# Warm-up matmuls on a ramp, a first slice loaded and split in quarters, and a hold in SyncE's load queue

## What was changed

Fifteen matmuls (WARM) on a ramp of numbers, which GpSimd writes with an iota into two tiles of h_stack, go ahead of the first group; their output lies in a bank that is begun anew later. The first slice of X1 and of Y1 is loaded as two quarters each (128 KB), those of X1 by SyncE, those of Y1 by ScalarE's queue, and is split by quarters. SyncE issues slice 1, waits for the second quarter of X1 and issues the other loads only then. TensorE takes the first slice in the order in which its quarters are split. At the end of the first group four high·low matmuls go ahead of the wait for the low part of A; in the queues of ScalarE and VectorE the first half of X of group 1 goes ahead of A of group 0. GpSimd makes the row numbers of the first gather with one instruction in place of two.

```diff
+WARM = 15
...
             sp.dma_start(ids_sb[:], ids).then_inc(ids_in, DMA)
-            for k in range(GC):
+            for c in range(2):
+                sp.dma_start(raw["X1"][:, 0, 0, c * SUB:(c + 1) * SUB], quarters[0, c]).then_inc(x_quarter_in[c], DMA)
+            load_first(1)
+            sp.wait_ge(x_quarter_in[1], DMA)
+            for k in range(2, GC):
                 load_first(k)
...
+            nc.gpsimd.iota(h_stack[:, 0:2], pattern=[[31847, 16], [-17321, 16]], base=-3000001,
+                           channel_multiplier=104729,
+                           allow_small_or_imprecise_dtypes=True).then_inc(warm_filled, 1)
             gp.wait_ge(ids_in, DMA)
 
-            nc.gpsimd.tensor_tensor(rows_sb[:], ids_sb[:, 0], ids_sb[:, 1], ALU.mult).then_inc(rows_ready, 1)
+            nc.gpsimd.tensor_scalar(rows_sb[:, 0:TILES], ids_sb[:, 0, 0:TILES], float(P), ids_sb[:, 2, 0:1],
+                                    ALU.mult, ALU.add).then_inc(rows_ready, 1)
             gp.wait_ge(rows_ready, 1)
-            nc.gpsimd.tensor_tensor(rows_sb[:], rows_sb[:], ids_sb[:, 2], ALU.add).then_inc(rows_ready, 1)
-            gp.wait_ge(rows_ready, 2)
             gather_a(0)
+            nc.gpsimd.tensor_scalar(rows_sb[:, TILES:], ids_sb[:, 0, TILES:], ids_sb[:, 1, TILES:TILES + 1],
+                                    ids_sb[:, 2, TILES:TILES + 1], ALU.mult, ALU.add).then_inc(rows_ready, 1)
...
-            act.wait_ge(warm_cleared, 1)
+            for c in range(2):
+                act.dma_start(raw["Y1"][:, 0, 0, c * SUB:(c + 1) * SUB], quarters[1, c]).then_inc(w_quarter_in[c], DMA)
+            act.wait_ge(warm_filled, 1)
             nc.scalar.activation(act_probe[:], h_stack[0:1, 0, 0:2].bitcast(f32), COPY)
-            for k in range(GC):
+            def x_quarter_high(c):
+                n = slice(c * SUB, (c + 1) * SUB)
+                act.wait_ge(x_quarter_in[c], DMA)
+                nc.scalar.activation(x_hi[:, 0, 0, n], raw["X1"][:, 0, 0, n],
+                                     COPY).then_inc((x_quarter_hi, x_hi_done)[c], 1)
...
+            x_quarter_high(0)
+            w_quarter_high(0)
+            w_quarter_high(1)
+            x_quarter_high(1)
+            for k in range(1, GC):
                 act.wait_ge(first_in["X1", k], DMA)
                 x_high(0, k, 1)
                 act.wait_ge(first_in["Y1", k], DMA)
                 w_high(0, k, 1)
+            act.wait_ge(half_in["X1", 0], DMA)
+            x_high(1, 0, 2)
             a_high(0)
...
-            nc.vector.memset(h_stack[:, 0:2].bitcast(f32), 0.0).then_inc(warm_cleared, 1)
...
+            x_quarter_low(0)
+            w_quarter_low(0)
+            w_quarter_low(1)
+            x_quarter_low(1)
+            for k in range(1, GC):
                 dve.wait_ge(x_hi_done, k + 1)
                 x_low(0, k, 1)
                 dve.wait_ge(w_hi_done, k + 1)
                 w_low(0, k, 1)
+            split_x(1, 0)
             a_low(0)
...
-                for k in range(GC):
+                for x_part in range(2):
+                    pair = (2 * x_part, 2 * x_part + 1)
+                    pe.wait_ge((x_quarter_hi, x_hi_done)[x_part], 1)
+                    for c in range(2):
+                        pe.wait_ge((w_quarter_hi, w_hi_done)[c], 1)
+                        for r in pair:
+                            plain(r, 0, c, "hh")
+                    for c in range(2):
+                        pe.wait_ge((w_quarter_lo, w_lo_done)[c], 1)
+                        for r in pair:
+                            plain(r, 0, c, "hl")
+                    pe.wait_ge((x_quarter_lo, x_lo_done)[x_part], 1)
+                    for c in range(2):
+                        for r in pair:
+                            plain(r, 0, c, "lh")
+                for k in range(1, GC):
...
+                for r in range(RT):
+                    high_low(0, r, GC - 1, r // 2)
                 pe.wait_ge(a_lo_done, 2)
                 for r in range(RT):
-                    wide(0, r, GC - 1, r // 2, False, False)
+                    high_high(0, r, GC - 1, r // 2, False)
+                    low_high(0, r, GC - 1, r // 2, False)
...
+            pe.wait_ge(warm_filled, 1)
+            for _ in range(WARM):
+                nc.tensor.matmul(acc[:, 7, 0:2 * P], h_stack[:, 0], h_stack[:, 0:2], start=True, stop=True)
             first_group()
```

More of the change, by code:

```diff
@@ L153, in product_of, with lora_kernel @@
     return PRODUCTS[n // RT // GROUPS_OF]
-def lora_kernel(nc, xT, wT, first_slices, second_halves, a_rows, b_rows, ids, row_mask, out):
+def lora_kernel(nc, xT, wT, quarters, first_slices, second_halves, a_rows, b_rows, ids, row_mask, out):
     f32, f32r, i32 = mybir.dt.float32, mybir.dt.float32r, mybir.dt.int32
@@ L193, in lora_kernel @@
         acc = ctx.enter_context(nc.psum_tensor("acc", [P, 8, BANK], f32))
-        first_in = {(name, k): sem(f"first_in_{name}_{k}") for name in ("X1", "Y1") for k in range(GC)}
+        first_in = {(name, k): sem(f"first_in_{name}_{k}") for name in ("X1", "Y1") for k in range(1, GC)}
         half_in = {(name, h): sem(f"half_in_{name}_{h}") for name in ("X1", "Y1") for h in range(2)}
@@ L202, in lora_kernel @@
         rows_ready = sem("rows_ready")
-        warm_cleared = sem("warm_cleared")
+        warm_filled = sem("warm_filled")
+        x_quarter_in = [sem(f"x_quarter_in{c}") for c in range(2)]
+        w_quarter_in = [sem(f"w_quarter_in{c}") for c in range(2)]
+        x_quarter_hi = sem("x_quarter_hi")
+        w_quarter_hi = sem("w_quarter_hi")
+        x_quarter_lo = sem("x_quarter_lo")
+        w_quarter_lo = sem("w_quarter_lo")
         cols_cleared = sem("cols_cleared")
@@ L275, in load_first @@
                 for n, name in enumerate(("X1", "Y1")):
-                    sp.dma_start(raw[name][:, 0, k], first_slices[k, n]).then_inc(first_in[name, k], DMA)
+                    sp.dma_start(raw[name][:, 0, k], first_slices[k - 1, n]).then_inc(first_in[name, k], DMA)
             def store_last(c):
@@ L365, in _ @@
                 gp.wait_ge(half_in[name, 1], DMA)
+            gp.wait_ge(rows_ready, 2)
             gather_b(0)
@@ L416, in split_half @@
                 for x_h in x_halves(g, h):
-                    wait_operand(product, "X", q, x_h)
-                    x_high(g, 2 * x_h, 2)
-                if h == 0 and product in H_PRODUCTS:
+                    if (g, x_h) != (1, 0):
+                        wait_operand(product, "X", q, x_h)
+                        x_high(g, 2 * x_h, 2)
+                if h == 0 and g != 1 and product in H_PRODUCTS:
                     a_high(g)
@@ L423, in split_half @@
                     w_high(g, 2 * w_h, 2)
+                if h == 0 and g == 1:
+                    a_high(g)
             def keep_p1(r):
@@ L454, in b_high, with w_quarter_high @@
                 nc.scalar.activation(b_stack[:], b_raw[:], COPY, scale=mask_sb[:, 0:1]).then_inc(b_hi_done, 1)
-            act.wait_ge(warm_cleared, 1)
+            for c in range(2):
+                act.dma_start(raw["Y1"][:, 0, 0, c * SUB:(c + 1) * SUB], quarters[1, c]).then_inc(w_quarter_in[c], DMA)
+            act.wait_ge(warm_filled, 1)
             nc.scalar.activation(act_probe[:], h_stack[0:1, 0, 0:2].bitcast(f32), COPY)
-            for k in range(GC):
+            def x_quarter_high(c):
[3 more added lines that the diff above has]
+                                     COPY).then_inc((x_quarter_hi, x_hi_done)[c], 1)
+            def w_quarter_high(c):
+                act.wait_ge(w_quarter_in[c], DMA)
+                nc.scalar.activation(w_hi[:, 0, 0, c, AC:AC + SUB], raw["Y1"][:, 0, 0, c * SUB:(c + 1) * SUB],
+                                     COPY).then_inc((w_quarter_hi, w_hi_done)[c], 1)
+            x_quarter_high(0)
[3 more added lines that the diff above has]
+            for k in range(1, GC):
                 act.wait_ge(first_in["X1", k], DMA)
@@ L608, in _, with x_quarter_low, w_quarter_low @@
                 nc.vector.memset(h_cols[:, s, ones].bitcast(f32), 1.0).then_inc(cols_cleared, 1)
-            for k in range(GC):
+            def x_quarter_low(c):
+                n = slice(c * SUB, (c + 1) * SUB)
+                dve.wait_ge((x_quarter_hi, x_hi_done)[c], 1)
+                nc.vector.tensor_tensor(x_lo[:, 0, 0, n], raw["X1"][:, 0, 0, n], x_hi[:, 0, 0, n],
+                                        ALU.subtract).then_inc((x_quarter_lo, x_lo_done)[c], 1)
+            def w_quarter_low(c):
+                n = slice(c * SUB, (c + 1) * SUB)
+                dve.wait_ge((w_quarter_hi, w_hi_done)[c], 1)
+                nc.vector.tensor_tensor(w_lo[:, 0, 0, n], raw["Y1"][:, 0, 0, n], w_hi[:, 0, 0, c, AC:AC + SUB],
+                                        ALU.subtract).then_inc((w_quarter_lo, w_lo_done)[c], 1)
+            x_quarter_low(0)
[3 more added lines that the diff above has]
+            for k in range(1, GC):
                 dve.wait_ge(x_hi_done, k + 1)
@@ L638, in _ @@
```

(14 more changed lines are left out.)

## The program it belongs to

```python
# x: (32, 128, 2048) f32; base_weight: (2048, 2048); 32 adapters of rank 16; ids: (32,)
def _L0_cond_ref(x, adapter_ids, base_weight, base_bias, lora_A_w, lora_B_w):
    result = jnp.einsum('bsd,od->bso', x, base_weight) + base_bias
    A = lora_A_w[adapter_ids]
    Bw = lora_B_w[adapter_ids]
    h = jnp.einsum('bsd,brd->bsr', x, A)
    lora_out = jnp.einsum('bsr,bor->bso', h, Bw)
    result = result + lora_out
    return result.astype(x.dtype)
x = x + _L0_cond_ref(x, itok_B_6_15, ...)
```

## The kernel as it stood

| | |
|---|---|
| median of 3 runs | 182.93 us (182.07 to 183.13) |
| the profiled execution's own time | 181.92 us |
| its span on the slowest core | 180.4 us (cores 178.7 to 180.4) |
| TensorE (PE) busy | 169.4 us, 94% |
| VectorE (DVE) busy | 134.0 us, 74% |
| ScalarE (ACT) busy | 76.6 us, 42% |
| GpSimd (POOL) busy | 20.2 us, 11% |
| DMA | 30.63 MB, mean 170 GB/s |

### Its profile

One profiled execution on the slowest core, in us unless ns is written; L12 is line 12 of the kernel. 1 busy time (PEld: TensorE's weight loads), 2 busy tenths in 40 slices (PEclk: granted clock), 3 DMA queues, 4 the chain that ended last, 5 costly groups with the idle time before them and its releaser, 6 DMA issues.

```text
span 180.4 us, 3265 instructions; the slowest of 8 cores (178.7 to 180.4 us)
## 1 busy us (share of the span) xinstructions
PE 169.4 (94%) x1137; PEld 157.6 (87%) x1137; DVE 134.0 (74%) x190; ACT 76.6 (42%) x110; POOL 20.2 (11%) x25
## 2 busy tenths in 40 slices
PE   0199999999999999999999999999999999999994
PEld 0199999999999999999999998888888888889883
DVE  1354945365969999999999894899999699993131
ACT  3444752357324691593805315728070350730000
POOL 1830274000040000002400000000140000000000
PEclk9999999999999999999999999999999999999999
DMA  4989999999999548900402997000040011431113
GB/s 67 267 288 341 341 329 301 299 332 335 349 356 330 219 145 203 385 25 0 116 4 76 265 300 294 0 0 0 2 120 0 0 58 58 182 113 57 58 60 116
DMA packets 8095, 30.63 MB, mean 170 GB/s; under 512 B 1296, under 2 KB 1552, under 8 KB 5776
## 3 DMA queue, kind: packets, MB, share of 16 engines
q1 hardware_dynamic: 7056, 27.29, 46.6%
q0 software_dynamic: 1024, 3.15, 6.0%
HBM read 26.23 MB, written 4.19 MB: 169 GB/s over the span
## 4 chain that ended last, share of the span: by engine, by line
PE 88%; DVE 3%; DMA 3%; issue 2%; ACT 1%; SPq 0%; DVEq 0%; ACTq 0%
PE acc L673 14%; PE acc L685 14%; PE acc L677 13%; PE acc L705 11%; PE acc L707 11%; PE acc L706 11%; PE acc L760 7%; DMA raw_Y<-first_slices 3%; PE acc L700 1%; PE acc L697 1%; PE acc L698 1%; PE acc L723 1%; PE acc L726 1%; PE acc L769 1%; DVE raw_X L523 1%
## 5 line engine op out<-in xcount | busy, mean ns | idle before, releaser
L673 PE MATMUL acc<-w_hi,x_hi 128*128 128x288 f32 (+1 forms) x228 | 66.3, 291 | 0.0
L685 PE MATMUL acc<-w_hi,x_lo 128*128 128x272 f32 (+1 forms) x228 | 64.8, 284 | 0.0
L677 PE MATMUL acc<-w_lo,x_hi 128*128 128x256 f32 x228 | 63.9, 280 | 0.0
L391 ACT ACTIVATE x_hi<-raw_X 128x1024 fp32r<-128x1024 f32 (+1 forms) x30 | 29.9, 1000 | 45.3 <-PE acc L707 25.0
L486 DVE TENSOR_TENSOR x_lo<-raw_X,x_hi 128x1024 fp32r<-128x1024 f32 (+1 forms) x30 | 34.3, 1151 | 15.5 <-ACT x_hi L391 15.4
L673 PEld LDWEIGHTS acc<-w_hi,x_hi 128*128 128x128 f32 x228 | 43.0, 189 | 0.0
L677 PEld LDWEIGHTS acc<-w_lo,x_hi 128*128 128x128 f32 x228 | 42.9, 188 | 0.0
L685 PEld LDWEIGHTS acc<-w_hi,x_lo 128*128 128x128 f32 x228 | 42.9, 188 | 0.0
L491 DVE TENSOR_TENSOR w_lo<-raw_Y,w_hi 128x1024 fp32r<-128x1024 f32 (+1 forms) x30 | 34.4, 1151 | 9.2 <-ACT w_hi L395 9.2
L705 PE MATMUL acc<-w_hi,x_hi 128*128 128x512 f32 x88 | 34.7, 394 | 0.0
L707 PE MATMUL acc<-w_hi,x_lo 128*128 128x512 f32 x88 | 34.5, 392 | 0.0
(11 more groups left out here) (56 smaller groups left out, 124.4 us busy)
## 6 DMA issues: line engine op xcount, KB each, us to landing
raw_X<-xT SPq DMA_DIRECT2D x10, 1024.0 KB, 22.3
raw_Y<-wT SPq DMA_DIRECT2D x8, 1024.0 KB, 17.6
out<-stage SPq DMA_DIRECT2D x15, 256.0 KB, 2.3
raw_X<-first_slices SPq DMA_DIRECT2D x4, 256.0 KB, 6.6
raw_Y<-first_slices SPq DMA_DIRECT2D x4, 256.0 KB, 6.9
raw_X<-second_halves SPq DMA_DIRECT2D x2, 512.0 KB, 11.3
raw_Y<-second_halves SPq DMA_DIRECT2D x2, 512.0 KB, 12.2
out<-stage SPq DMA_DIRECT2D x2, 128.0 KB, 1.7
```

What stands on the lines that cost most here:

```text
L391: nc.scalar.activation(x_hi[:, g % 2, k:k + n], what, COPY).then_inc(x_hi_done, 1)
L673: nc.tensor.matmul(acc[:, 2 * r + c, n], x_hi[:, g % 2, k, r * P:(r + 1) * P], w_hi[:, g % 2, k, c, n], start=first, stop=False, skip_grou ...
L677: nc.tensor.matmul(acc[:, 2 * r + c, AC:AC + SUB], x_hi[:, g % 2, k, r * P:(r + 1) * P], w_lo[:, g % 2, k, c * SUB:(c + 1) * SUB], start=F ...
L685: return nc.tensor.matmul(acc[:, 2 * r + c, n], x_lo[:, g % 2, k, r * P:(r + 1) * P], w_hi[:, g % 2, k, c, n], start=False, stop=last, ski ...
```

## Measured

New time over old: 1.0263, so slower.

The changed kernel took 187.57 us (median of 4 runs, 186.64 to 187.96) against 182.65 us for the kernel before beside it: a ratio of 1.0263, interval 1.021 to 1.0316. It is 4.9 us slower; the range ended at 182.8 us. The profiled execution took 187.87 us with a span of 186.1 us.

What follows compares the result with a forecast made beforehand. TensorE, busy 94% of the span, was taken as the bound. Start terms of 2.21 and some 2 us made 4.2, about 3 after the first group, cut by later waits to a 1.6 us gain: 181.3 us, range 179.6 to 182.8.

Steps and rivals of the forecast that it cites:

- A first matmul near 6 us, some 2 us earlier: Start of the first slice: smaller first loads let TensorE's first matmul, then at 8.22 us, start some 2 us earlier.
- 2.21 us of slow start, moved by the warm-ups to a time when TensorE idles: First slice's 24 matmuls took 5.06 us, the next slice's 2.85; warm-ups would move the 2.21 us difference into idle time.
- A lead of about 3 us by the end of the first group: Of 4.2 us saved at the start, about 3 us remain after the first group, as slices 2 and 3 land no sooner.
- VectorE's 1.30 us of idle time as the cap on the gain: Before VectorE takes h at 51.09 us: with unchanged weight landings, the turning matmul at 61.38 us moves by 1.30 us at most.
- The way to slower, by a hold that delays the whole load queue (183.7 us): Slice 2 issued at 5.5 us, not 3.4: loads slip 2.1 us, turning matmul 0.8 us later; slower by over 1%: 0.05.

## Looking back

### Why the prediction was wrong

The forecast was 181.3 us, 1.6 us faster; the kernel took 187.57 us, 4.9 us slower than before. The main cause: at the end of the first group TensorE idled 1.2 to 2.6 us on six of eight cores, waiting for the low part of A (the gathered adapter rows), and 1.3 to 4.0 us after the wait the granted clock fell to 0.5 for 3.4 to 10.2 us. On five of the six, A had landed 0.5 to 1.1 us ahead of the half of X behind which the change had queued its split; on the sixth A itself landed late, at 20.1 us. A seventh core fell after a wait of 1.94 us for its third slice. The slowest core lost 1.6 us to the wait and 5.1 us to the clock; the one core that waited only 0.24 us there and kept its clock had a span of 179.3 us, against 178.7 to 180.4 us before.

The runs show this from three sides. With A put back ahead of X the kernel took 185.21 us, with the hold on SyncE also taken out 182.82 us. With 18 matmuls of zeros in place of the idle time, and nothing else changed, cores with a fallen clock (a mean under 0.995) went from 29 of 32 to 6 of 24; the time came down less, to 185.14 us, as the zeros cost some 2 us themselves. And the kernel before, with only a wait of TensorE added at that place, took 189.94 us and fell on 27 of 32 cores. Without the warm-ups the changed kernel took 187.2 us, so they are not the cause.

The Trainium skill (TensorE: Matmul & The Clock Gate, "HAM oscillation — how this bites in real kernels") describes bursts of matmuls with waits for data between them, after which the engine runs at half clock. The trace agrees in kind, with half clock after waits of 1.2 to 2.6 us; the waits that the page draws are longer, some 3 to 5 us, and for this kernel the measured ones count.

Point by point:

- **A first matmul near 6 us, some 2 us earlier.** Half right. The first matmul came at 5.1 to 7.0 us, median 6.6 us. But the prediction measured from the slowest core of before, at 8.22 us; the median of its eight cores is 7.3 us. The term was 0.7 us, not 2.
- **2.21 us of slow start, moved by the warm-ups to a time when TensorE idles.** This failed. The warm-ups ended at 5.15 us, and TensorE then idled 0.5 to 1.8 us on six cores before its first data. By matmul spacing, 16 to 28 of the first real matmuls on these cores still ran at the slow pace, against 17 to 26 on all cores before. On the two cores whose first real matmul came within 0.2 us of the warm-ups it was 2 and 7. On the slowest core the pace rose only in the batch that began at 12.05 us. Warm-ups that end ahead of the data did not do what was counted on.
- **A lead of about 3 us by the end of the first group.** This is the step that failed worst. It took the landing of the slices as the bound and left out the next wait, for A, although the diff moved A behind X and the hold moved X's issue from 5.42 to 8.27 us. On the core that kept its clock 1.1 us arrived; on the others a wait and half a clock came in its place.
- **VectorE's 1.30 us of idle time as the cap on the gain.** It did not bind. On the core that kept its clock the weights of group 3 were taken at 40.05 us (41.60 before), VectorE idled 1.74 us for TensorE ahead of h (the low-rank part), and the matmul that turns h came at 60.27 us, 1.11 us earlier. TensorE set that point, with the 1.1 us it had.
- **The way to slower, by a hold that delays the whole load queue (183.7 us).** It named the right part of the diff, but not the mechanism that cost the time. The hold was longer than thought: slice 2 was issued at 6.2 to 7.9 us, not at 5.5. The large loads did come later: ScalarE took the first 1 MB block at 24.8 to 29.7 us, on the cores whose rows show it, against 24.5 to 26.3 us before. But in the profiled run only one core's TensorE waited for one of them (1.79 us); what cost the time was the half of X in front of A. With the hold alone taken out the kernel took 186.73 us, 0.8 us less, which is not clear of the noise.
- **The clock after the start, taken as given.** In 96 runs of a core of the kernel before it never fell, and the prediction did not ask what keeps it up. There TensorE starts late and slowly, and in the profiled run its data was ahead of it on all cores but one, which waited 0.68 us.

Even without the falls there was little to win. Cores with a clock of at least 0.995 had a median span of 178.6 us with the order, the hold and the four moved matmuls all undone, against 179.6 us for the kernel before beside it. But 13 of 32 cores still fell in that form, in the profiled run after waits for A, for a slice or for the first data, and since the slowest of eight cores sets the time it took 184.18 us.

What stays open: five cores fell at 21.9 to 24.5 us with no idle time near, at the end of the first group, where with the change 24 of 32 matmuls are 32 or 16 columns wide. Two of them had A ahead of X, two had the hold taken out as well, and one had the wait filled with zeros. In the kernel before and in the form with all three undone, which keep four matmuls of 256 columns more in that stretch, no profiled core fell so. Yet putting these four back lowered neither the time nor the count of falls, so the part of this stretch is not settled.

### What to carry to other kernels

Before an engine is made to start earlier, list its next waits and ask when each of them is released; work that lands later must not stand ahead of it in an in-order queue. Price a new wait of TensorE not only by its length: add half of the time that the clock may then stay low (here 1.7 to 5.1 us for waits of 1.2 to 2.6 us), and remember that with eight cores the unluckiest one sets the time. Here warm-ups shortened the slow start only where they ran up to the first real matmul.

### What the runs showed of the hardware

- A low clock outlasted its cause: on the slowest core it stayed at 0.5 for 10.2 us in which TensorE was busy all the time, and in the kernel before with a wait added for up to 13.7 us, of which only the first 0.6 us lay in the wait.
- The same wait did not always bring a fall. A core of the changed kernel waited 1.79 us to 39.1 us, with full-width matmuls before and behind, and kept its clock; a core of the kernel before with a wait added kept it after 1.70 us, and another fell after 0.28 us.
- The page's clock line does not mark the slow start: it prints a 9 from the first slice on, while the first matmuls stood 0.21 us apart and later ones 0.12 us. The Trainium skill (TensorE: Matmul & The Clock Gate, "What's actually happening") says that the halved clock is the engine's default and that activity lifts it. The spacing in these traces agrees.
